# Context split moved from VectorE to ScalarE and GpSimd in a fused cross-attention layer

### What does this kernel compute?

```python
Q = _split_heads(query @ Wq.T + bq, B, LQ)
K = _split_heads(key @ Wk.T + bk, B, LK)
V = _split_heads(value @ Wv.T + bv, B, LK)
scores = jnp.einsum('bhqd,bhkd->bhqk', Q, K) / np.sqrt(HD)
scores = jnp.where(mask[:, None, :, :] == 0, jnp.float32(-1000000000.0), scores)
attn = jax.nn.softmax(scores, axis=-1)
ctx = jnp.einsum('bhqk,bhkd->bhqd', attn, V)
ctx = ctx.transpose(0, 2, 1, 3).reshape(B, LQ, H)
out = ctx @ Wo.T + bo
x = out + query
mu = jnp.mean(x, axis=-1, keepdims=True)
var = jnp.mean(jnp.square(x - mu), axis=-1, keepdims=True)
return (x - mu) / jnp.sqrt(var + EPS) * ln_g + ln_b
```

### Which lines change?

For all groups but the last, ScalarE rounds the normalised context into `ctx_hi` and GpSimd subtracts to get `ctx_lo`; VectorE keeps the split of the last group. The inverse deviations of the output rows are computed on GpSimd for three rows of a sequence in one go (the fourth with its own unit), now in four instructions in place of three, and the casts, splits, loads, biases, normalisations and scalings of rows are moved to other units.

```diff
-    CASTS = {14: ((1, 0),), 15: ((1, 1),), 0: ((1, 2), (1, 3)), 3: ((0, 0), (0, 1)),
+    CASTS = {14: ((1, 0), (1, 1)), 15: ((1, 2), (1, 3)), 3: ((0, 0), (0, 1)),
              4: ((0, 2), (0, 3))}
-    SPLITS = {1: ((1, 0), (1, 1), (1, 2), (1, 3)), 4: ((0, 0), (0, 1)), 5: ((0, 2), (0, 3))}
+    SPLITS = {0: ((1, 0), (1, 1), (1, 2), (1, 3)), 4: ((0, 0), (0, 1), (0, 2), (0, 3))}
...
-    LOADED = (4, 4, 5, 7)
-    BIASED = (None, None, 3, 6)
-    INVERSE, NORMED, SCALED = (3, 3, 5, 6), (4, 4, 5, 6), (7, 7, 9, 7)
+    LOADED = (4, 3, 4, 5)
+    BIASED = (None, None, 2, 1)
+    NORMED, SCALED = (7, 7, 8, 6), (8, 10, 9, 7)
...
+    def split_group(self, y):
+        g, k = divmod(y - 5, NC)
+        return g if k == 0 and 0 <= g < LAST and g % NG else None
+
+    def first_group(self, y):
+        g, k = divmod(y, UPS)
+        return NG * g if k == 8 and 0 <= g < NB else None
...
+def deviations(n):
+    seq, at = divmod(n, NC)
+    return 2 * seq + (at + 1 if seq == NB - 1 else 1 + at // 3)
...
-            def inverse_deviation(tile):
-                n = PLAN.o[tile]
-                at = slice(n % NC, n % NC + 1)
+            def inverse_deviation(n, at):
+                done = deviations(n)
                 pool.wait_ge(row_moments, n + 1)
                 if n >= NC:
                     pool.wait_ge(row_normed, n - NC + 1)
...
-                nc.gpsimd.tensor_scalar(shift[:, at], moments[:, n % NC, 0:1], rstd[:, at], -1.0,
-                                        ALU.mult, ALU.mult).then_inc(shift_ready, 1)
+                nc.gpsimd.tensor_tensor(shift[:, at], moments[:, at, 0], rstd[:, at],
+                                        ALU.mult).then_inc(mean_scaled, 1)
+                pool.wait_ge(mean_scaled, done)
+                nc.gpsimd.tensor_scalar(shift[:, at], shift[:, at], -1.0, None,
+                                        ALU.mult).then_inc(shift_ready, 1)
+
+            def split_ctx(g):
+                pool.wait_ge(ctx_rounded, g + 1)
+                nc.gpsimd.tensor_tensor(ctx_lo[:, g % CS],
+                                        recipT[:, :, :].rearrange("p a q -> p (a q)"),
+                                        ctx_hi[:, g % CS].bitcast(FP32),
+                                        ALU.subtract).then_inc(ctx_split, 1)
...
-                for tile in PLAN.rows_due(y, PLAN.INVERSE):
-                    inverse_deviation(tile)
+                if y % UPS == 8 and y >= UPS:
+                    inverse_deviation(NC * (y // UPS) - 2, slice(0, 3))
+                if PLAN.first_group(y) is not None:
+                    split_ctx(PLAN.first_group(y))
...
+                if PLAN.split_group(y) is not None:
+                    split_ctx(PLAN.split_group(y))
+                if y % UPS == 9 and y >= UPS:
+                    inverse_deviation(NC * (y // UPS) - 1, slice(3, 4))
...
+            def round_ctx(g):
+                act.wait_ge(normed, g + 1)
+                if g < CS:
+                    act.wait_ge(wk_scratch, 2 * FULL)
+                else:
+                    act.wait_ge(proj_done, PLAN.no["O", g // NG - 1, NC - 1] + 1)
+                if g % NG >= 2:
+                    act.wait_ge(bias_ready, NC * min(g // NG + 2, NB))
+                nc.scalar.copy(ctx_hi[:, g % CS],
+                               recipT[:, :, :].rearrange("p a q -> p (a q)")).then_inc(ctx_rounded, 1)
...
+                    if wave == 0 and PLAN.split_group(y) is not None:
+                        round_ctx(PLAN.split_group(y))
+                    if wave and PLAN.first_group(y + 1) is not None:
+                        round_ctx(PLAN.first_group(y + 1))
...
-                for lag, first in ((1, False), (3, True)):
-                    if PLAN.sums(y - lag):
-                        g = PLAN.sums(y - lag)[1]
-                        if g < LAST and (g % NG == 0) == first:
-                            split_ctx(g)
```

More of the change, by code:

```diff
@@ L201, in xattn_program @@
         masked_t, warm = sb("masked_t", [P, 1]), sb("warm", [P, 1])
-        eps_t, half_t = sb("eps_t", [P, 1]), sb("half_t", [P, 1])
+        eps_t, half_t = sb("eps_t", [P, NC]), sb("half_t", [P, NC])
         exp_banks = banks("exp_banks", HG)
@@ L253, in xattn_program @@
         eps_added, rstd_ready = sem("eps_added"), sem("rstd_ready")
-        shift_ready = sem("shift_ready")
+        mean_scaled, shift_ready = sem("mean_scaled"), sem("shift_ready")
         row_normed, row_scaled, row_done = sem("row_normed"), sem("row_scaled"), sem("row_done")
@@ L405, in _ @@
                 if at == 7 and 0 < seq < NB:
-                    load_input(seq, 2)
+                    load_input(seq, 2, (0, 1))
                 if PLAN.stack_group(y + 1):
@@ L413, in _ @@
                             wk_scratch)
+                if at == 8 and 0 < seq < NB:
+                    load_input(seq, 2, (2, 3))
                 for tile in PLAN.rows_ahead(y, PLAN.LOADED):
@@ L503, in inverse_deviation @@
                     pool.wait_ge(row_normed, n - NC + 1)
-                nc.gpsimd.tensor_tensor(rstd[:, at], moments[:, n % NC, 1:2], eps_t[:, :],
+                nc.gpsimd.tensor_tensor(rstd[:, at], moments[:, at, 1], eps_t[:, at],
                                         ALU.add).then_inc(eps_added, 1)
-                pool.wait_ge(eps_added, n + 1)
-                nc.gpsimd.tensor_tensor(rstd[:, at], rstd[:, at], half_t[:, :],
+                pool.wait_ge(eps_added, done)
+                nc.gpsimd.tensor_tensor(rstd[:, at], rstd[:, at], half_t[:, at],
                                         ALU.pow).then_inc(rstd_ready, 1)
-                pool.wait_ge(rstd_ready, n + 1)
-                nc.gpsimd.tensor_scalar(shift[:, at], moments[:, n % NC, 0:1], rstd[:, at], -1.0,
-                                        ALU.mult, ALU.mult).then_inc(shift_ready, 1)
+                pool.wait_ge(rstd_ready, done)
+                nc.gpsimd.tensor_tensor(shift[:, at], moments[:, at, 0], rstd[:, at],
[9 more added lines that the diff above has]
+                                        ALU.subtract).then_inc(ctx_split, 1)
             def scale_row(tile):
@@ L563, in _ @@
             for n in range(NC):
-                inverse_deviation(("O", NB - 1, n))
+                inverse_deviation(PLAN.o["O", NB - 1, n], slice(n, n + 1))
         @block.scalar
@@ L630, in normalise_row @@
                 n = PLAN.o[tile]
-                act.wait_ge(shift_ready, n + 1)
+                act.wait_ge(shift_ready, deviations(n))
                 nc.scalar.activation(rows[:, n % NC], rows[:, n % NC], ACT.Identity,
@@ L642, in _ @@
             act.wait_ge(consts_made, 5)
-            nc.scalar.copy(warm[:, :], eps_t[:, :]).then_inc(table_loaded, 1)
+            nc.scalar.copy(warm[:, :], eps_t[:, 0:1]).then_inc(table_loaded, 1)
             for y in range(START, END):
@@ L665, in _ @@
                     cast(*c)
-                for tile in PLAN.rows_due(y, PLAN.NORMED):
-                    normalise_row(tile)
                 s, c = divmod(y + 8, UPS)
@@ L670, in _ @@
                     convert_mask(s, c)
+                for tile in PLAN.rows_due(y, PLAN.NORMED):
+                    normalise_row(tile)
             for n in range(NC):
@@ L793, in normalise_ctx, with split_last_ctx @@
                                         ALU.mult).then_inc(normed, 1)
[L795 to L802, removed]
+            def split_last_ctx():
+                dve.wait_ge(normed, GROUPS)
                 normed_ctx = recipT[:, :, :].rearrange("p a q -> p (a q)")
[L804 to L807, removed]
+                nc.vector.tensor_copy(ctx_hi[:, LAST % CS], normed_ctx).then_inc(ctx_rounded, 1)
+                dve.wait_ge(ctx_rounded, GROUPS)
+                nc.vector.tensor_tensor(ctx_lo[:, LAST % CS], normed_ctx,
+                                        ctx_hi[:, LAST % CS].bitcast(FP32),
                                         ALU.subtract).then_inc(ctx_split, 1)
@@ L825, in row_aggregate @@
                 if n >= NC:
-                    dve.wait_ge(shift_ready, n - NC + 1)
+                    dve.wait_ge(shift_ready, deviations(n - NC))
                 nc.vector.bn_aggr(moments[:, n % NC], stats[:, n % NC]).then_inc(row_moments, 1)
@@ L855, in _ @@
                     if PLAN.sums(y)[1] == LAST:
-                        split_ctx(LAST)
+                        split_last_ctx()
                 if tile and tile[0] == "O":
```

### Where does the old version spend its time?

How to read it: one execution, slowest core, us unless ns; L and a number is a source line. 1 busy time by engine, 2 the same in 40 slices (tenths; PEclk the granted TensorE clock), 3 DMA queues, 4 the chain that set the end, 5 groups by cost and what they waited for, 6 DMA issues and landing times.

```text
span 1902.3 us, 25511 instructions
## 1 busy us (share of the span) xinstructions
PE 1696.6 (89%) x7997; PEld 1066.0 (56%) x7997; DVE 1394.9 (73%) x2978; ACT 1324.4 (70%) x1496; POOL 1372.0 (72%) x876
## 2 busy tenths in 40 slices
PE   7799998989899899988989999899989989999885
PEld 5455555556555555555656555556555655555532
DVE  6567777877677777787877777787776777777764
ACT  3567676877678577776867777587776867777564
POOL 5647777777678678777777777678776877777665
PEclk9899999999899899999999999899999999999878
DMA  6866474766647467484766647476575656647211
GB/s 238 259 197 178 129 221 136 206 179 163 200 128 225 144 184 205 126 242 127 212 165 178 206 130 211 135 199 190 150 219 134 210 159 178 199 135 216 77 45 55
DMA packets 180197, 327.55 MB, mean 172 GB/s; under 512 B 37344, under 2 KB 37344, under 8 KB 180064
## 3 DMA queue, kind: packets, MB, share of 16 engines
q1 hardware_dynamic: 180064, 325.93, 59.6%
HBM read 236.72 MB, written 89.13 MB: 171 GB/s over the span
## 4 chain that ended last, share of the span: by engine, by line
PE 63%; DVE 18%; DMA 10%; issue 7%; POOL 1%; ACT 1%; SPq 0%; DVEq 0%; POOLq 0%; ACTq 0%
PE proj_bank L1042 30%; PE ctx_bank L956 10%; PE ring L925 10%; DMA stack_scratch<-qk_lo 9%; PE exp_banks L940 9%; DVE ctx_hi L804 5%; DVE ring L725 4%; DVE ctx_lo L806 3%; PE ring L976 2%; DVE qk_lo L766 2%; PE ring L985 1%; DVE maxes L725 1%; DVE qk_hi L763 1%; DVE stats L820 1%; ACT qk_hi L626 1%
## 5 line engine op out<-in xcount | busy, mean ns | idle before, releaser
L725 DVE CUSTOM_DVE_ANT_0 ring<-ring,bias 128x512 f32<-128x512 f32 x1024 | 688.8, 708 | 257.1 <-PE ring L925 256.5
L606 ACT ACTIVATE probs<-exp_banks 128x1024 f32<-128x1024 f32 x512 | 524.5, 1025 | 473.0 <-PE exp_banks L940 468.6
L577 ACT CAST exp_banks<-biasT 128x1024 f32<-128x1024 bf16 x512 | 520.7, 1017 | 23.7 <-ACT probs L606 0.4
L925 PE MATMUL ring<-k_stack,q_stack 96*128 96x512 f32 x1024 | 354.1, 419 | 84.5 <-DVE maxes L725 77.9
L477 POOL TENSOR_TENSOR total<-total,probs 128x2048 f32<-128x2048 f32 x63 | 292.9, 4649 | 101.3 <-ACT probs L606 95.4
L485 POOL TENSOR_TENSOR total<-total,probs 128x1024 f32<-128x1024 f32 x126 | 302.8, 2419 | 60.0 <-ACT probs L606 52.7
L940 PE MATMUL exp_banks<-q_stack,k_stack 98*128 98x512 f32 x1024 | 336.7, 412 | 2.4 <-ACT exp_banks L577 2.4
L925 PEld LDWEIGHTS ring<-k_stack,q_stack 96*128 96x128 f32 x1024 | 200.9, 196 | 169.4 <-DVE maxes L725 122.6
L956 PE MATMUL ctx_bank<-probs,v 128*32 128x512 f32 x2048 | 291.7, 643 | 0.9 <-DVE recipT L792 0.9
L477 POOL TENSOR_TENSOR total<-probs 128x2048 f32<-128x2048 f32 x63 | 291.2, 4623 | 0.0
L940 PEld LDWEIGHTS exp_banks<-q_stack,k_stack 98*128 98x128 f32 x1024 | 201.5, 198 | 60.7 <-issue 10.9
(11 more groups left out here) (128 smaller groups left out, 2423.3 us busy)
## 6 DMA issues: line engine op xcount, KB each, us to landing
w_tile<-w_scratch SPq DMA_DIRECT2D x120, 512.0 KB, 3.7
k_stack<-stack_scratch SPq DMA_DIRECT2D x192, 256.0 KB, 4.6
q_stack<-stack_scratch SPq DMA_DIRECT2D x192, 256.0 KB, 6.7
stack_scratch<-qk_hi SPq DMA_DIRECT2D x128, 256.0 KB, 2.8
stack_scratch<-qk_lo SPq DMA_DIRECT2D x128, 256.0 KB, 3.8
c_raw<-cT_dram SPq DMA_DIRECT2D x64, 256.0 KB, 4.0
x_raw<-xT_dram SPq DMA_DIRECT2D x64, 256.0 KB, 4.8
mask_raw<-mask_dram SPq DMA_DIRECT2D x64, 256.0 KB, 3.9
```

Of the source, the lines that this page charges most:

```text
L577: nc.scalar.copy(exp_banks[:, 2 - 2 * wave:4 - 2 * wave, :], biasT[:, kc:kc + 1, :].to_broadcast([P, 2, L])).then_inc(seeded, 1)
L606: nc.scalar.activation(probs[:, u % PS, 2 - 2 * wave:4 - 2 * wave, :], exp_banks[:, 2 - 2 * wave:4 - 2 * wave, :], ACT.Exp).then_inc(exps, 1)
L725: nc.vector.tensor_tensor_reduce(out=ring[:, n % 2], in0=ring[:, n % 2], in1=bias[:, c], scale=1.0, scalar=LOWEST, op0=ALU.subtract, op1=A ...
L925: nc.tensor.matmul(ring[:, n % 2], q_stack[0:3 * D, at, c * P:(c + 1) * P], k_stack[0:3 * D, at, :], start=True, stop=True).then_inc(ring_ ...
```

### What were the times without the change?

| | before |
|---|---|
| median of 3 runs | 1905.25 us (1899.55 to 1906.51) |
| profiled execution | 1904.05 us, span 1902.3 us |
| TensorE busy | 1696.6 us (89%), granted clock 0.944 of full |
| VectorE busy | 1394.9 us (73%) |
| of it rounding copy `ctx_hi` (L804), 64 | 102.5 us, mean 1601 ns |
| of it low part `ctx_lo` (L806), 64 | 140.3 us, mean 2192 ns |
| ScalarE busy | 1324.4 us (70%) |
| GpSimd busy | 1372.0 us (72%) |
| chain that ended last | PE 63%, DVE 18% (`ctx_hi` L804 5%, `ctx_lo` L806 3%), DMA 10%, issue 7% |

### Faster or slower?

The kernel now needs 11.6% less time.

The changed kernel takes 1683.53 us (1682.83 to 1685.78, 4 runs) against 1904.55 us (1899.55 to 1906.51, 4 runs) before: a ratio of 0.8845, 95% interval 0.8826 to 0.8864.

A forecast was written before the change was run, and what follows sets the result against it. The prediction took TensorE to bound the kernel, held up wherever VectorE splits the context. Direct waits -115, clock -35 and queueing of moved work +20 gave -130 us, so 1775 us, range 1735 to 1835 us.

The forecast's parts named there:

- The mechanism: In VectorE's context split, the rounding copy is kept waiting by GpSimd's use of the same memory: 1601 ns against 616 ns on ScalarE.
- the clock's term: TensorE's granted clock averages 0.944, worth 106 us; about a third, 35 us, should come back as idle gaps shrink.
- TensorE's direct waits: TensorE waits 57.8 us on the low part and 77.9 us on the score maxima; 115 of 135.7 us counted as gone.
- The reason given for the maxima: TensorE's 45 waits on score maxima, nearly as often as other groups have a split, should mostly be VectorE in a split.
- The charge of 20 us: For work moved to ScalarE and GpSimd: later exponentials, and output tiles or sum transposes waiting behind GpSimd's queue, 20 us added.
- The slower outcome: VectorE's sums wait one GpSimd addition in each of 63 groups for the context buffer, 290 us: about 1950 us; slower 0.06.

### Why was the prediction right in direction and too small?

The main cause of the 221 us is that VectorE no longer splits the context, a step in which its instructions stood still until a GpSimd addition had ended: with that part of the change alone the kernel went from 1900.5 to 1747.1 us, 153 us. Nearly all of the rest, 61 us, came from loading the next sequence's mask in two halves: with it added, the kernel took 1686.5 us, and its ratio to the kernel before, 0.8857, lies within the interval of the whole change (0.8826 to 0.8864). The shares depend on what else is in the kernel: taken back out of the whole change, the split costs 183 us and the mask load 70 us.

- The mechanism was right: the split stood still behind GpSimd's additions. The prediction inferred it from one cast of 4.58 us and a mean of 1.6 us against 0.62 us on ScalarE. Two idle instructions of the split's forms, put back on VectorE in the changed kernel, cost 156 us; two idle transposes of longer undisturbed time in the same places cost 2.6 us. So it was neither VectorE's load nor its place in the queue.
- The step that failed first: the sum held no term for the loads that the change moves. The prediction spoke of the split only and took the other parts at nothing, without a reason. The forecast of 1775 us, with its range of 1735 to 1835 us, held the kernel with the split moved alone (1747.1 us); the missing term is the mask load, 61 us added to the split, 70 us when taken back out of the whole change. The mask tiles stood in the DMA queue ahead of the store of Q's low half, and VectorE may write K's high half only after that store.
- That term was hard to see in the profile before, since the split hid part of it. VectorE's wait for the store of Q's low half was 33.1 us before, and 55.4 us with the split moved alone. With the split left on VectorE, all other parts of the change together brought 34 us, and that wait fell to 9.8 us. That the faster units leave the store less time is argued from these numbers, not tested by itself.
- The step that failed second: the clock's term, 35 us, was too small. With the split moved alone, TensorE's busy time for the same 7997 matmuls fell by 60.0 us (1696.6 to 1636.6), and with the whole change by 84.8 us (to 1611.8). The prediction's own way of counting, the missing share of the granted clock times the span, is an estimate and gives less: 0.056 x 1902 = 106 us lost before, 0.035 x 1744 = 61 us with the split moved alone and 0.020 x 1684 = 34 us after the whole change, so 45 and 73 us came back.
- TensorE's direct waits, on the low part and on the score maxima behind a split, were sized right: 115 of 135.7 us were counted as gone, and 116.5 us were gone with the split moved alone. The reason given for the maxima was only partly right: the 45 waits are not one for each group. Of 77.9 us, 63.7 stand in units 8 and 14, behind the first and the third group of a sequence; the second group's split is not held. What stayed, 16.8 us, stands in other units.
- The charge of 20 us for waiting behind GpSimd's queue did not come about that way: after the change VectorE's wait for GpSimd's low part is 4.2 us in all. What the split's move alone did cost was TensorE's wait for VectorE's low halves of Q and K, which grew from 32.0 to 52.1 us and which the mask load in halves then brought down to 19.2 us. That the size agrees is luck.
- The slower outcome, VectorE's sums held one GpSimd addition per group (290 us), did not occur: the low part is issued ahead of the long addition in GpSimd's own order, and VectorE waited for it 1.4 us at most.
- The grouped inverse deviations and the other moved row steps show no effect beyond the noise: 1686.5 us without them and 1683.5 us with them where the mask is loaded in halves, 1747.1 and 1753.3 us where it is loaded in one go.

### What carries over to other kernels?

When the duration of an elementwise step jumps between a short time and the length of another engine's instruction, ask whether it is held and not slow: look at the shortest, median and longest time of the group, and lay the other engine's instructions beside the long ones. Moving it to engines on which it takes longer can win: here 0.62 us on ScalarE and 1.28 us on GpSimd replaced an undisturbed 0.42 + 0.69 us on VectorE, whose means were 1.6 + 2.2 us. When a change also moves loads, look for the next small store behind them in the same queue and for who waits for it: here two 256 KB loads per sequence ahead of such a store were worth 61 to 70 us of the whole time.

### What did the runs show of the hardware?

- A VectorE cast or two-input subtraction between tensors in SBUF that started while GpSimd was adding up exponentials ended only after that addition: 0.28 to 0.29 us after it in the 31 such casts of the kernel before, 0.55 to 0.56 us after it in the 30 subtractions, with 0.9 to 4.4 us of the addition left. VectorE transposes from SBUF to SBUF, put in the same places of the changed kernel, took 0.69 to 0.71 us in all 126 cases, 92 of them started during such an addition. The Trainium skill, "SBUF — State Buffer", section "Who interferes with whom", says that VectorE and GpSimd share one pair of ports as an exclusive lock, and that two kinds of VectorE instruction contend for it: a copy or cast that runs in a two-port mode, and an instruction with two SBUF inputs when the GpSimd instruction reads SBUF. The trace agrees (4.58 and 4.95 us against 0.42 and 0.69).
- GpSimd is held as well: its short two-input instruction on the score maxima took 335 ns on average before, with 0.67 us where it met the second group's split, and 221 ns after, when VectorE's split was gone.
- A stall of TensorE cost more than its length: in unit 2, 3.85 us of standing still, and the same 29 matmuls then took 8.75 us in place of 5.80. The windows of unit 2 (the first line, before; the second, after; length, busy us of PE, PEld, DVE, ACT, POOL, granted clock, DMA share, GB/s) show a granted clock of 0.73 where it had waited, which is a mixture of the two levels 1.2 and 2.4 GHz, and 1.00 after the change.

```profile
992.20:1004.80 12.60, 8.75 (x29) 5.27 (x28) 8.85 (x14) 4.07 (x4) 6.19 (x2) 0.73 0.19 60
```

```profile
882.00:887.80 5.80, 5.80 (x29) 3.82 (x29) 4.66 (x11) 4.09 (x4) 5.66 (x2) 1.00 0.28 74
```

- With the split moved alone, a store of 256 KB issued behind 3 MB of loads in the same queue (four mask tiles, six stack loads, one weight tile of 512 KB) let its waiter go 8.6 us after its issue; its 15 waits ended 7.2 to 9.8 us after the issue. With two of the mask tiles behind the store it was 5.2 us in the same place, and 4.2 to 6.9 us in 17 waits.
